# Spreading SyncE's transfers between the tile loads of a mixture-of-experts kernel, and sending the last chunk out in three pieces

## The chip, the cores and the metric

The kernel runs on one core of one Trainium2 chip. The metric is device time in microseconds (us), the median of several runs of the program.

## What is computed

The reference is one block of a network: 16 sequences of 256 tokens with 128 channels. Two parts follow each other, each with a layer norm, a modulation by a condition vector and a gate. The first is a WKV recurrence along time. The second, which matters here, is a mixture of 8 experts of which each token uses two:

```python
logits = x @ gate_w.T
routing_weights, selected = phi_routing(logits)          # two experts for each token
wte = zeros((T, E)).at[arange(T)[:, None], selected].add(routing_weights)
for e in range(E):
    h = silu(x @ w1[e].T) * (x @ w3[e].T)
    out = out + wte[:, e:e + 1] * (h @ w2[e].T)
x = x + gb * out
```

## The kernel before, in words

**Stages.** The 4096 tokens are worked through in 8 chunks of 512 (NCH = 8; a chunk is 4 token tiles of 128, TILES). For each chunk the first half computes the recurrence, the second layer norm, the logits and the routing. GpSimd then scatters each token's row twice, once for each choice, into the DRAM tensor `expert_rows` (line 496), where every expert has a region of its own. The second half is the expert phase: 71 tiles (NT) of 128 rows from `expert_rows`, one after the other, each belonging to one expert.

**One expert tile.** SyncE (SP) reads the tile's row number from a table in SBUF and loads 65 KB from `expert_rows` into one of 8 buffers X (`load_tile`, line 337; RING = 8). TensorE turns the tile (line 635), VectorE splits it into a high and a low part (lines 1328 and 1330), TensorE does the gate and up products (lines 684 to 686), ScalarE the silu (929), VectorE the product (1337), TensorE turns it (693), ScalarE or VectorE copies it (934, 1343), TensorE does the down product (701), ScalarE weighs it (939), and GpSimd scatters the 128 result rows into the DRAM tensor `choice_rows` (line 477, `send`). These steps are interleaved: step s on TensorE is gate and up of tile s, the turn of tile s+1, the turn of the hidden rows of s-1 and down of s-2. On VectorE, step s is: split tile s+1, the product of tile s, then whatever else is due.

**Buffers.** `refill(j)` (line 341) waits until the scatter of tile j-8 has landed (`y_landed`) and loads tile j into the buffer that it had. So SP issues one load per tile, in order, and everything else that SP issues stands between these loads in program order.

**Two tables.** Table 1 gives the tiles 0 to 24 (SURE = 25); they are known full after four chunks. Table 2 gives the other 46 and is made by VectorE in the first steps of the expert phase (`plan_rest`, lines 1201 to 1234). It orders tiles by levels: level 0 has the rows of the first 6 chunks (FIRST_OUT_CHUNKS), the next the rows of 7, the last those of 8. COVERED gives for each level the number of tiles after which all its rows are surely done: 55, 63 and 71. `cnts` holds the rows per expert at each level; `count_rows` (line 1161) takes them from the running counters `base`, which `place` (line 1236) moves on from the counts that TensorE makes in `ranks` (line 552).

**SP's order in the expert phase** (lines 346 to 412): the loads 0 to 23; a wait for `ends_ready`; eight pad writes of 65 KB, which fill up the end of each expert's rows (line 358), each with a register load (357); the read of `gates2`, 1 MB, one DMA (359); loads 24 to 31, with load 25 behind waits for table 2, the pads and the last scatters of rows; loads 32 to 63; a wait for the first 55 tiles' results (`landed`); then the fetches of chunks 0 to 3 at once (`fetch`, line 375: 512 KB, both choices of a chunk, from `choice_rows` into one of 4 slots); loads 64 and 65, fetch 4, the store of chunk 0 (`ship`, line 380), load 66, fetch 5, ship 1, loads 67 to 70; fetch 6 after 63 tiles; ships 2 to 5.

**Output.** VectorE adds each chunk's two choices (`gather`, line 1345), multiplies by the gate (`gate`, 1350) and adds to `xs` (`finish`, 1357). They stand in VectorE's program at fixed steps: `gather(c)` at step 59 + 2c, right behind the product of that step, followed by `gate(c)`; `finish(c)` one step later. A `gather` whose fetch has not landed holds up all of VectorE, the split of the next tile too. The last chunk is worked in two halves (`last_half`, 1362): when all 71 results have landed, SP fetches the first half (408, 256 KB) and ScalarE's queue the second (966, 256 KB); VectorE does three operations on each; each half is then stored (411, 968; 128 KB each).

Of the kernel before, what the change touches and what calls it, by code (L numbers as in the profile page):

```python
# [14 lines left out]
P = 128  # L15
# [14 lines left out]
SURE_CHUNKS = 4  # L30
FIRST_OUT_CHUNKS = 6
HEAD = 2 * RING
SURE = -(-(2 * CHUNK * SURE_CHUNKS - E * (P - 1)) // P)
REST = NT - SURE
LEVELS = NCH - FIRST_OUT_CHUNKS + 1
SEGS = LEVELS * E
COVERED = [(2 * CHUNK * (FIRST_OUT_CHUNKS + n) + E * (P - 1)) // P for n in range(LEVELS)]
FLAT_FROM = COVERED[0] // RING * RING + (RING if COVERED[0] % RING else 0)
YSLOTS = 4
HIGH_COLS = 1024  # L40
ROUNDMAGIC = 12582912.0
# [17 lines left out]
def block_program(nc, x_d, par_d, wproj_d, gatew_d, w1_d, w3_d, w2_d, cT_d, wmod_d, out_d):  # L59
    with ExitStack() as ctx:  # L60
# [21 lines left out]
        def rank_bank(r):  # L82

            at = pBack if isinstance(r, int) and r >= ROUNDS - 2 else pAttn
            return at[:, 0:PAIRT * E], at[:, 128:128 + E]


        ident = sb("ident", [P, P])
# [221 lines left out]
        def _(sp):  # L310
# [34 lines left out]

            sp.wait_ge(S("table1_ready"), 1)
            sp.wait_ge(S("rows_landed"), PAIR_DMAS * SURE_ROUNDS)
            for b in range(RING):
                load_tile(b, b)
            first_loop = SURE // RING  # L350
            with sp.Fori(1, first_loop, 1) as i:
                for b in range(RING):
                    sp.wait_ge(S(f"y_landed{b}"), i * 16)
                    load_tile(i * RING + b, b)
            sp.wait_ge(S("ends_ready"), 1)
            for e in range(E):
                row = sp.value_load(ends_row[0:1, e:e + 1], min_val=e * REGION, max_val=e * REGION + TOKENS)
                sp.dma_start(rows_d[bass.ds(row, P), :], padrow[:]).then_inc(S("pads_landed"), 16)
            sp.dma_start(gates2.rearrange("p b c -> p (b c)"),
                         gates_d[1].rearrange("b c -> (b c)").partition_broadcast(P)).then_inc(S("gates2_loaded"), 16)  # L360

            for j in range(first_loop * RING, (first_loop + 1) * RING):
                if j == SURE:
                    sp.wait_ge(S("table2_ready"), 1)
                    sp.wait_ge(S("dummy_stored"), 16 * RING)
                    sp.wait_ge(S("pads_landed"), 16 * E)
                    sp.wait_ge(S("rows_late"), PAIR_DMAS * (NCH - SURE_CHUNKS) // 2)
                refill(j)
            with sp.Fori(first_loop + 1, NT // RING, 1) as i:
                for b in range(RING):  # L370
                    sp.wait_ge(S(f"y_landed{b}"), i * 16)
                    load_tile(i * RING + b, b)
# [13 lines left out]
                for n in range(j - RING, j):  # L386
                    sp.wait_ge(S(f"y_landed{n % RING}"), 16 * (n // RING + 1))

            landed(COVERED[0])
            for c in range(YSLOTS):  # L390
                fetch(c)
            refill(64)
            refill(65)
            fetch(4)
            ship(0)
            refill(66)
            fetch(5)
            ship(1)
            for j in range(67, NT):
                refill(j)  # L400
            landed(COVERED[1])
            fetch(6)
            ship(2)
            ship(3)
            ship(4)
            ship(5)
            landed(COVERED[2])
            sp.dma_start(ych_both(NCH - 1, 0, HALF), choices(NCH - 1, 0, HALF)).then_inc(S("y_half0"), 16)
            ship(6)
            sp.wait_ge(S("out_half"), 1)  # L410
            sp.dma_start(out_rows[:, -TILES:-HALF, :], xs[:, -TILES:-HALF, :]).then_inc(S("out_stored"), 16)
            sp.wait_ge(S("out_stored"), 16 * (NCH + 1))


        @block.gpsimd
# [96 lines left out]
        def _(pe):  # L512
# [39 lines left out]
            def ranks(r):  # L552

                pe.wait_ge(S("hots_ready"), r + 1)
                if ranks.step is not None:
                    pe.wait_ge(S("x1_ready"), ranks.step)
                w = window(r)
                n = w.stop - w.start
                hv = hots[:, w, :].rearrange("p t e -> p (t e)")
                pRank, pCount = rank_bank(r)  # L560
                pe.matmul(pRank[:, 0:n * E], before[:], hv, start=True, stop=False)
                for d in range(1, n):
                    m = pe.matmul(pRank[:, d * E:n * E], ones[:], hv[:, 0:(n - d) * E], start=False, stop=d == n - 1)
                for t in range(n):
                    m = pe.matmul(pCount, ones[:], hv[:, t * E:(t + 1) * E], start=t == 0, stop=t == n - 1)
                m.then_inc(S("ranks_ready"), 1)
# [205 lines left out]
        def _(act):  # L772
# [190 lines left out]
            act.wait_ge(S("out_ready"), NCH - YSLOTS)  # L963
            for n in range(NT - RING, NT):
                act.wait_ge(S(f"y_landed{n % RING}"), 16 * (n // RING + 1))
            act.dma_start(ych_both(NCH - 1, HALF, TILES), choices(NCH - 1, HALF, TILES)).then_inc(S("y_half1"), 16)
            act.wait_ge(S("out_half"), 2)
            act.dma_start(out_rows[:, -HALF:, :], xs[:, -HALF:, :]).then_inc(S("out_stored"), 16)


        @block.vector
        def _(dve):
# [88 lines left out]
            shift1_(1)  # L1061
            dve.wait_ge(S("edges_ready"), 1)
            dve.wait_ge(S("wdecay_ready"), 2)
            dve.wait_ge(S("tables"), 12)

            def decay_args(c):

# [168 lines left out]
            def place(r):  # L1236

                w = window(r)
                n = w.stop - w.start
                pRank, pCount = rank_bank(r)  # L1240
                dve.wait_ge(S("ranks_ready"), r + 1)
                dve.tensor_tensor(pos[:, w, :], pRank[:, 0:n * E].rearrange("p (t e) -> p t e", e=E),
                                  bc(base[:], 1, n), ALU.add).then_inc(S("pos_ready"), 1)
                dve.wait_ge(S("pos_ready"), r + 1)
                dve.tensor_tensor(base[:], base[:], pCount, ALU.add).then_inc(S("ranks_read"), 1)
                dve.tensor_tensor(hpos[:, :, w, :], hot[:, :, w, :], bc(pos[:, w, :], 1, 2), ALU.mult)\
                    .then_inc(S("hpos_ready"), 1)
# [111 lines left out]
                xc = xs[:, c * TILES:(c + 1) * TILES, :]  # L1359
                dve.tensor_tensor(xc, xc, ych(c, 0), ALU.add).then_inc(S("out_ready"), 1)  # L1360

            def last_half(h):

                k0, k1 = h * HALF, (h + 1) * HALF
                y0, y1 = (ych(NCH - 1, g, k0, k1) for g in range(2))
                xc = xs[:, (NCH - 1) * TILES + k0:(NCH - 1) * TILES + k1, :]
                dve.wait_ge(S(f"y_half{h}"), 16)
                dve.tensor_tensor(y0, y0, y1, ALU.add).then_inc(S("half_step"), 1)
                dve.wait_ge(S("half_step"), h * 2 + 1)
                dve.tensor_tensor(y0, y0, bc(gates2[:, NCH * SEQS - SEQS + h, :], 1, HALF), ALU.mult)\  # L1370
                    .then_inc(S("half_step"), 1)
                dve.wait_ge(S("half_step"), h * 2 + 2)
                dve.tensor_tensor(xc, xc, y0, ALU.add).then_inc(S("out_half"), 1)

            def tile_step(s, b):
                flat = isinstance(s, int)
# [31 lines left out]
            def last_chunk(s):  # L1408

                if s == 0:  # L1410
                    place(ROUNDS - 2)
                elif s == 1:
                    weigh(ROUNDS - 2)
                    count_rows(cnts[:, 1, :], ROUNDS - 1)
                elif s == 2:
                    dve.wait_ge(S("logits_ready"), NCH)
                    dve.tensor_copy(LL[:, 0, TILES:, :],
                                    pLastLogit.rearrange("p (t e) -> p t e", e=E)).then_inc(S("logits_read"), 1)
                    dve.wait_ge(S("logits_read"), NCH)
                    go_last(2)  # L1420
                elif s == 3:
                    go_last(6)
                elif s == 4:
                    go_last(STAGES)
                elif s == RANK_AT:
                    place(ROUNDS - 1)
                elif s == RANK_AT + 1:
                    weigh(ROUNDS - 1)
                    dve.wait_ge(S("ranks_read"), ROUNDS)
                    dve.tensor_copy(ends_row[:], base[0:1, :]).then_inc(S("ends_ready"), 1)  # L1430
                    count_rows(cnts[:, 2, :], ROUNDS).then_inc(S("counted"), 1)
                    dve.wait_ge(S("counted"), 1)

            take_x(0, 0, first=True, src=pFirstXt)
# [11 lines left out]
            with dve.Fori(0, (FLAT_FROM - HEAD) // RING, 1) as i:  # L1446
                for b in range(RING):
                    tile_step(i * RING + (HEAD + b), b)
            dve.wait_ge(S("gates2_loaded"), 16)
            for s in range(FLAT_FROM, NT + 1):  # L1450
                tile_step(s, s % RING)
            finish(FIRST_OUT_CHUNKS)
            for h in range(2):
                last_half(h)


# ---- launch: one core; the host only lays weights out
# [28 lines left out]
```

## Time and profile before

| what | us |
|---|---|
| median of 3 runs (381.50, 381.51, 384.74) | 381.51 |
| the profiled execution, its own time | 382.99 |
| span of the profiled execution | 381.2 |
| TensorE busy in it | 314.6 |
| VectorE busy in it | 263.3 |

The span runs from the first to the last instruction of the profiled execution; its own time is 1.79 us longer. The granted TensorE clock was 0.91 in the mean of the span, where 1.00 is 2.4 GHz and 0.50 is 1.2 GHz. All times in the rows below are from the span's start.

### The profile page before, as it was taken

The numbers are of one execution on the slowest core, as the hardware profiler recorded it, in microseconds if no ns is written. First come the engines' busy times: TensorE is split into PE (matmuls) and PEld (weight loads), VectorE is DVE, ScalarE is ACT, GpSimd is POOL, SyncE is SP. The second block draws the span as 40 slices with busy tenths as digits, with TensorE's granted clock in tenths as the row PEclk, the third lists the DMA queues.
The fourth block names the chain that finished last, engine by engine and source line by source line (L and its number), as shares of the span: only waits on it lengthen the run. The fifth ranks groups of instructions, "written<-read, shape, count | busy, mean of one in ns | idle before, by whom it ended". The sixth has DMA issues, their size and how long they took to land.

```text
span 381.2 us, 7552 instructions
## 1 busy us (share of the span) xinstructions
PE 314.6 (83%) x1765; PEld 244.4 (64%) x1766; DVE 263.3 (69%) x760; ACT 185.4 (49%) x361; POOL 155.8 (41%) x186
## 2 busy tenths in 40 slices
PE   2838677688697776989999869999999999789960
PEld 2414335344363464868888768898888888678850
DVE  3687997998999878766665526566566665277752
ACT  4457798889975645253333313333333334435530
POOL 2082001157757677555675313333333333413440
PEclk9987998698866769999999969999999999989995
DMA  7699106071193142121222431111111111574513
GB/s 242 186 251 389 53 0 111 0 138 50 37 179 104 49 92 65 43 57 56 65 78 70 107 124 42 42 44 53 42 48 49 42 49 50 149 224 119 150 41 110
DMA packets 28905, 36.22 MB, mean 95 GB/s; under 512 B 4765, under 2 KB 21569, under 8 KB 28496
## 3 DMA queue, kind: packets, MB, share of 16 engines
q1 hardware_dynamic: 21712, 18.67, 18.6%
q0 software_dynamic: 6624, 16.86, 16.1%
q10 hardware_dynamic: 544, 0.39, 0.3%
q8 instruction: 11, 0.18, 0.2%
q14 instruction: 14, 0.11, 0.1%
HBM read 24.27 MB, written 12.09 MB: 95 GB/s over the span
## 4 chain that ended last, share of the span: by engine, by line
PE 49%; DVE 17%; issue 10%; ACT 10%; DMA 6%; SPq 3%; POOL 3%; DVEq 0%; ACTq 0%; POOLq 0%
PE bank L701 14%; PE bank L684 7%; PE bank L686 6%; PE bank L685 6%; PE bank L693 6%; DMA hrow<-choice_rows 2%; DMA choice_rows<-arena,X 2%; POOL choice_rows L477 2%; DVE bn L995 2%; PE bank L635 2%; DVE pmax L1070 2%; DVE arena L1087 1%; PE bank L610 1%; PE bank L594 1%; DMA X<-expert_rows 1%
## 5 line engine op out<-in xcount | busy, mean ns | idle before, releaser
L477 POOL DMA_INDIRECT choice_rows<-arena,X x71 | 69.9, 985 | 126.8 <-ACT arena L939 112.3
L701 PE MATMUL bank<-w,arena 128*128 x568 | 77.2, 280 | 1.8 <-DVE xTl L1330 1.0
L939 ACT ACTIVATE arena<-bank,X 128x128 f32<-128x128 f32 x71 | 26.1, 367 | 100.8 <-PE bank L701 100.8
L701 PEld LDWEIGHTS bank<-w,arena 128*128 128x128 f32 x568 | 70.7, 196 | 3.1 <-issue 3.0
L1328 DVE CAST xTh<-bank 128x128 fp32r<-128x128 f32 x71 | 20.6, 291 | 73.2 <-PE bank L635 72.1
L684 PE MATMUL bank<-w13h,xTh 128*128 x142 | 62.9, 443 | 5.6 <-DVE xTl L1330 5.6
L686 PE MATMUL bank<-w13h,xTl 128*128 x142 | 56.6, 398 | 0.0
L685 PE MATMUL bank<-w,xTh 128*128 x142 | 56.6, 398 | 0.0
L929 ACT ACTIVATE arena<-bank 128x512 f32<-128x512 f32 x71 | 42.3, 598 | 28.6 <-PE bank L686 28.5
L1337 DVE TENSOR_TENSOR arena<-arena,bank 128x512 f32<-128x512 f32 x71 | 48.1, 677 | 2.8 <-ACT arena L929 2.5
L693 PE MATMUL bank<-ident,arena 128*128 128x128 f32 x284 | 43.7, 277 | 1.8 <-DVE arena L1343 1.6
L496 POOL DMA_INDIRECT expert_rows<-hrow,slot x32 | 33.5, 1046 | 15.3 <-issue 15.3
L693 PEld LDWEIGHTS bank<-ident,arena 128*128 128x128 f32 x284 | 33.6, 143 | 9.1 <-issue 2.7
L1343 DVE COPY arena<-bank 128x512 f32<-128x512 f32 x56 | 38.2, 682 | 0.0
L533 PE MATMUL bank<-hT,wnow 128*128 128x512 f32 x48 | 30.8, 730 | 7.3 <-DVE arena L1094 4.2
L496 POOL DMA_INDIRECT expert_rows<-hrow,slot_last x32 | 31.2, 974 | 9.6 <-issue 9.4
L684 PEld LDWEIGHTS bank<-w13h,xTh 128*128 128x128 f32 x142 | 27.3, 193 | 9.4 <-issue 6.1
L686 PEld LDWEIGHTS bank<-w13h,xTl 128*128 128x128 f32 x142 | 27.0, 190 | 6.7
L534 PE MATMUL bank<-hT,wprev 128*128 128x512 f32 x48 | 29.9, 709 | 0.0
L685 PEld LDWEIGHTS bank<-w,xTh 128*128 128x128 f32 x142 | 27.3, 192 | 3.2
L468 POOL DMA_DIRECT2D w<-in_w x8 | 7.2, 1057 | 42.6 <-ACT w L887 42.6
L635 PE MATMUL bank<-ident,X 128*128 128x128 f32 x71 | 19.7, 278 | 4.2 <-DMA X<-expert_rows 4.2
(181 smaller groups left out, 461.2 us busy)
## 6 DMA issues: line engine op xcount, KB each, us to landing
X<-expert_rows SPq DMA_DIRECT2D x71, 65.0 KB, 1.9
w13h<-in_w POOLq DMA_DIRECT2D x8, 512.0 KB, 8.2
w<-in_w POOLq DMA_DIRECT2D x8, 512.0 KB, 8.0
hrow<-choice_rows SPq DMA_DIRECT2D x7, 512.0 KB, 5.9
w<-in_w SPq DMA_DIRECT2D x1, 2048.0 KB, 12.0
out<-xs SPq DMA_DIRECT2D x7, 256.0 KB, 4.6
choice_rows<-arena,X POOLq DMA_INDIRECT x71, 2.4
expert_rows<-padrow SPq DMA_DIRECT2D x16, 65.0 KB, 4.2
```

Of the source, the lines that this page charges most:

```text
L477: pool.indirect_dma_start(y_d, bass.IndirectOffsetOnAxis(ap=X[b][:, C:C + 1].bitcast(U32), axis=0), yy[b][:], None, bounds_check=2 * TOKEN ...
L496: pool.indirect_dma_start(rows_d, bass.IndirectOffsetOnAxis(ap=places[:, g, t:t + 1].bitcast(U32), axis=0), hrow[:, q % 2, t // TILES, g, ...
L533: pe.matmul(seq2(dst[:]), wnow[:, n, :], hT[:, buf, :, 1:], start=True, stop=False)
L534: pe.matmul(seq2(dst[:]), wprev[:, n, :], hT[:, buf, :, 0:T], start=False, stop=True).then_inc(S(done), 1)
L684: pe.matmul(dst[b % 2][:], xh, wh, start=True, stop=False)
L685: pe.matmul(dst[b % 2][:], xh, wl, start=False, stop=False)
L686: pe.matmul(dst[b % 2][:], xl, wh, start=False, stop=True).then_inc(S(done), 1)
L693: m = pe.transpose(pHt[:, k * P:(k + 1) * P], hh[b % 2][:, k * P:(k + 1) * P], ident[:])
L701: m = pe.matmul(pY, hhT[b % 2][:, k * P:(k + 1) * P], w2[:, bass.ds(off + k * P, P)], start=k == 0, stop=k == FB - 1)
L929: act.activation(sg[b % 2][:], pGate[b % 2][:], ACT.Silu).then_inc(S("silu_ready"), 1)
L1337: dve.tensor_tensor(hh[b % 2][:], sg[b % 2][:], pUp[b % 2][:], ALU.mult).then_inc(S("h_ready"), 1)
L1343: dve.tensor_copy(hhT[b % 2][:], pHt[:]).then_inc(S("hT_done"), 1)
```

## The change

1. SP's loads up to tile 31 are written out flat. After the loads 8 to 15, SP waits for `ends_ready`; from load 16 to 23 one pad write follows each load; the read of `gates2` is cut into four DMAs of 256 KB behind the loads 28 to 31.
2. From load 56 on SP's order is flat too. The wait for the first 55 tiles stands behind load 62, which itself has waited for the last of them. `fetch` 0, 1, 2, 3, 4 and 5 follow the loads 62, 63, 65, 67, 69 and 70; `ship` 0 and 1 follow the loads 69 and 70 and their fetches.
3. Table 2 has four levels: 24, 28, 30 and 32 token tiles, so COVERED is 55, 63, 67 and 71. The counts at level 30 come from two more matmuls in the last `ranks` and one more VectorE addition in the last `place`. The plan's tensors are 32 columns wide for 24; one more memset on GpSimd at the start.
4. The last chunk goes in three pieces: its first two token tiles once 67 tiles have landed (SP, 256 KB), then one token tile each by SP and by ScalarE's queue when all 71 have landed (128 KB each). VectorE does three operations on each piece, and each piece is stored by itself (128, 64 and 64 KB).

```diff
+FLAT_TO = 4 * RING
+GATE_PARTS = 4
-LEVELS = NCH - FIRST_OUT_CHUNKS + 1
+LEVEL_TILES = [TILES * FIRST_OUT_CHUNKS, TILES * (NCH - 1), TILES * NCH - TILES // 2, TILES * NCH]
+LEVELS = len(LEVEL_TILES)
-COVERED = [(2 * CHUNK * (FIRST_OUT_CHUNKS + n) + E * (P - 1)) // P for n in range(LEVELS)]
+COVERED = [(2 * P * n + E * (P - 1)) // P for n in LEVEL_TILES]
+FETCH_AFTER = {62: (0,), 63: (1,), 65: (2,), 67: (3,), 69: (4,), 70: (5,)}
...
+            for j in range(RING, HEAD):
+                refill(j)
+            sp.wait_ge(S("ends_ready"), 1)
+            for j in range(HEAD, HEAD + E):
+                refill(j)
+                pad(j - HEAD)
+            for j in range(HEAD + E, FLAT_TO):
                 if j == SURE:
                     sp.wait_ge(S("table2_ready"), 1)
                     sp.wait_ge(S("dummy_stored"), 16 * RING)
                     sp.wait_ge(S("pads_landed"), 16 * E)
                     sp.wait_ge(S("rows_late"), PAIR_DMAS * (NCH - SURE_CHUNKS) // 2)
                 refill(j)
-            with sp.Fori(first_loop + 1, NT // RING, 1) as i:
+                if j >= FLAT_TO - GATE_PARTS:
+                    load_gates2(j - (FLAT_TO - GATE_PARTS))
+            with sp.Fori(FLAT_TO // RING, FLAT_FROM // RING, 1) as i:
...
-            landed(COVERED[0])
-            for c in range(YSLOTS):
-                fetch(c)
-            refill(64)
-            refill(65)
-            fetch(4)
-            ship(0)
-            refill(66)
-            fetch(5)
-            ship(1)
-            for j in range(67, NT):
+            for j in range(FLAT_FROM, NT):
                 refill(j)
+                if j == COVERED[0] + RING - 1:
+                    landed(COVERED[0])
+                for c in FETCH_AFTER.get(j, ()):
+                    fetch(c)
+                if j >= NT - 2:
+                    ship(j - (NT - 2))
             landed(COVERED[1])
             fetch(6)
             ship(2)
             ship(3)
             ship(4)
+            landed(COVERED[2])
+            sp.dma_start(ych_both(NCH - 1, 0, HALF), choices(NCH - 1, 0, HALF)).then_inc(S("y_part0"), 16)
             ship(5)
-            landed(COVERED[2])
-            sp.dma_start(ych_both(NCH - 1, 0, HALF), choices(NCH - 1, 0, HALF)).then_inc(S("y_half0"), 16)
             ship(6)
-            sp.wait_ge(S("out_half"), 1)
+            sp.wait_ge(S("out_part"), 1)
             sp.dma_start(out_rows[:, -TILES:-HALF, :], xs[:, -TILES:-HALF, :]).then_inc(S("out_stored"), 16)
-            sp.wait_ge(S("out_stored"), 16 * (NCH + 1))
+            landed(COVERED[3])
+            sp.dma_start(ych_both(NCH - 1, HALF, HALF + 1), choices(NCH - 1, HALF, HALF + 1)).then_inc(S("y_part1"), 16)
+            sp.wait_ge(S("out_part"), 2)
+            sp.dma_start(out_rows[:, -2:-1, :], xs[:, -2:-1, :]).then_inc(S("out_stored"), 16)
+            sp.wait_ge(S("out_stored"), 16 * (NCH + 2))
...
+                if isinstance(r, int) and r == ROUNDS - 1:
+                    for t in range(HALF):
+                        pe.matmul(pHalf, ones[:], hv[:, t * E:(t + 1) * E], start=t == 0, stop=t == HALF - 1)
...
+                if isinstance(r, int) and r == ROUNDS - 1:
+                    dve.tensor_tensor(cnts[:, 2, :], cnts[:, 1, :], pHalf, ALU.add)
...
-            for h in range(2):
-                last_half(h)
+            last_part(0, 0, 0, HALF)
+            last_part(1, 1, HALF, HALF + 1)
+            last_part(2, 1, HALF + 1, TILES)
```

`last_part` is `last_half` for the token tiles k0 to k1 of the chunk. On ScalarE's queue the fetch and the store of the second half become those of the last token tile alone.

## Rows read from the trace of the kernel before

**Rows 1.** Page: span; busy time, share of the span and instructions by engine
```profile
span 381.2 us, 7552 instructions
PE 314.6 (83%) x1765; PEld 244.4 (64%) x1766; DVE 263.3 (69%) x760; ACT 185.4 (49%) x361; POOL 155.8 (41%) x186
```

**Rows 2.** Waits, 144 to 382 us: us in total, times, longest
```profile
PE bank L684 <- DVE xTl L1330: 5.6, 3, 4.0
PE bank L635 <- DMA X<-expert_rows: 4.2, 1, 4.2
```

**Rows 3.** Timeline of TensorE: start, us, line, [idle before <- releaser]
```profile
214.94 0.27 PE L635 MATMUL bank<-ident,X 128*128 128x128 f32 x1
216.29 0.48 PE L684 MATMUL bank<-w13h,xTh 128*128 x1
222.10 0.47 PE L635 MATMUL bank<-ident,X 128*128 128x128 f32 x1 [4.15 <-DMA X<-expert_rows]
...
240.14 0.48 PE L684 MATMUL bank<-w13h,xTh 128*128 x1
...
328.22 0.48 PE L684 MATMUL bank<-w13h,xTh 128*128 x1
...
335.35 0.50 PE L684 MATMUL bank<-w13h,xTh 128*128 x1 [4.04 <-DVE xTl L1330]
...
342.67 0.48 PE L684 MATMUL bank<-w13h,xTh 128*128 x1
```

**Rows 4.** Timeline of SP's queue: issues, merged where neighbours are alike
```profile
208.04 8.08 SPq L358 DMA_DIRECT2D expert_rows<-padrow  x8
216.16 0.43 SPq L359 DMA_DIRECT2D arena<-gate_scratch  x1
```

**Rows 5.** The chain that ended last: start, us, what
```profile
206.76 0.34 SPq L339
...
217.47 4.58 DMA X<-expert_rows
...
324.04 2.62 DMA choice_rows<-arena,X
...
327.46 0.34 SPq L339
...
328.26 4.98 DMA hrow<-choice_rows
...
372.59 3.75 DMA hrow<-choice_rows
```

**Rows 6.** Windows: stretch, length, busy of five engines, PEclk, DMA, GB/s
```profile
165.00:175.00 10.00, 8.24 (x52) 6.76 (x51) 5.54 (x21) 5.61 (x9) 4.81 (x6) 1.00 0.21 60
222.10:227.60 5.50, 5.50 (x21) 4.88 (x22) 1.78 (x4) 0.96 (x2) 0.98 (x1) 0.52 0.11 26
240.00:328.00 88.00, 88.00 (x591) 78.06 (x590) 53.95 (x123) 31.52 (x65) 30.41 (x31) 1.00 0.17 47
```

**Rows 7.** Fetches of line 378: us from issue to landing, seven of them
```profile
DMA to landing us min/median/max: 3.9/5.9/7.7
```

**Rows 8.** Page, DMA issues: out<-in, queue, count, KB each, us to landing
```profile
X<-expert_rows SPq DMA_DIRECT2D x71, 65.0 KB, 1.9
out<-xs SPq DMA_DIRECT2D x1, 128.0 KB, 1.8
```

**Rows 9.** Timeline of VectorE around the first fetch and at the end
```profile
327.70 0.68 DVE L1337 TENSOR_TENSOR arena<-arena,bank 128x512 f32<-128x512 f32 x1
...
333.27 0.69 DVE L1348 TENSOR_TENSOR hrow<-hrow 128x512 f32<-128x512 f32 x1 [4.89 <-DMA hrow<-choice_rows]
...
378.53 0.42 DVE L1373 TENSOR_TENSOR xs<-xs,hrow 128x256 f32<-128x256 f32 x1
```

**Rows 10.** Timeline: four matmuls for a count, and a 128x128 operation of VectorE
```profile
163.66 0.24 PE L565 MATMUL bank<-hots,ones 128*128 128x8 bf16 x4
...
215.25 0.29 DVE L1328 CAST xTh<-bank 128x128 fp32r<-128x128 f32 x1 [1.03 <-PE bank L635]
```

More of the change, by code:

```diff
@@ L84, in rank_bank @@
             at = pBack if isinstance(r, int) and r >= ROUNDS - 2 else pAttn
-            return at[:, 0:PAIRT * E], at[:, 128:128 + E]
+            return at[:, 0:PAIRT * E], at[:, 128:128 + E], at[:, 144:144 + E]
         ident = sb("ident", [P, P])
@@ L347, in _, with pad, load_gates2 @@
             sp.wait_ge(S("rows_landed"), PAIR_DMAS * SURE_ROUNDS)
[L348 to L356, printed above, removed]
+            for j in range(RING):
+                load_tile(j, j)
+            def pad(e):
                 row = sp.value_load(ends_row[0:1, e:e + 1], min_val=e * REGION, max_val=e * REGION + TOKENS)
                 sp.dma_start(rows_d[bass.ds(row, P), :], padrow[:]).then_inc(S("pads_landed"), 16)
-            sp.dma_start(gates2.rearrange("p b c -> p (b c)"),
-                         gates_d[1].rearrange("b c -> (b c)").partition_broadcast(P)).then_inc(S("gates2_loaded"), 16)
-            for j in range(first_loop * RING, (first_loop + 1) * RING):
+            def load_gates2(n):
+                part = B // GATE_PARTS
+                sp.dma_start(gates2[:, n * part:(n + 1) * part, :].rearrange("p b c -> p (b c)"),
+                             gates_d[1, n * part:(n + 1) * part].rearrange("b c -> (b c)").partition_broadcast(P))\
+                    .then_inc(S("gates2_loaded"), 16)
+            for j in range(RING, HEAD):
[5 more added lines that the diff above has]
+            for j in range(HEAD + E, FLAT_TO):
                 if j == SURE:
@@ L559, in ranks @@
                 hv = hots[:, w, :].rearrange("p t e -> p (t e)")
-                pRank, pCount = rank_bank(r)
+                pRank, pCount, pHalf = rank_bank(r)
                 pe.matmul(pRank[:, 0:n * E], before[:], hv, start=True, stop=False)
@@ L965, in _ @@
                 act.wait_ge(S(f"y_landed{n % RING}"), 16 * (n // RING + 1))
-            act.dma_start(ych_both(NCH - 1, HALF, TILES), choices(NCH - 1, HALF, TILES)).then_inc(S("y_half1"), 16)
-            act.wait_ge(S("out_half"), 2)
-            act.dma_start(out_rows[:, -HALF:, :], xs[:, -HALF:, :]).then_inc(S("out_stored"), 16)
+            act.dma_start(ych_both(NCH - 1, HALF + 1, TILES), choices(NCH - 1, HALF + 1, TILES)).then_inc(S("y_part2"), 16)
+            act.wait_ge(S("out_part"), 3)
+            act.dma_start(out_rows[:, -1:, :], xs[:, -1:, :]).then_inc(S("out_stored"), 16)
         @block.vector
@@ L1063, in _ @@
             dve.wait_ge(S("wdecay_ready"), 2)
-            dve.wait_ge(S("tables"), 12)
+            dve.wait_ge(S("tables"), 9 + LEVELS)
             def decay_args(c):
@@ L1239, in place @@
                 n = w.stop - w.start
-                pRank, pCount = rank_bank(r)
+                pRank, pCount, pHalf = rank_bank(r)
                 dve.wait_ge(S("ranks_ready"), r + 1)
+                if isinstance(r, int) and r == ROUNDS - 1:
+                    dve.tensor_tensor(cnts[:, 2, :], cnts[:, 1, :], pHalf, ALU.add)
                 dve.tensor_tensor(pos[:, w, :], pRank[:, 0:n * E].rearrange("p (t e) -> p t e", e=E),
@@ L1360, in finish, with last_part @@
                 dve.tensor_tensor(xc, xc, ych(c, 0), ALU.add).then_inc(S("out_ready"), 1)
-            def last_half(h):
-                k0, k1 = h * HALF, (h + 1) * HALF
+            def last_part(n, h, k0, k1):
                 y0, y1 = (ych(NCH - 1, g, k0, k1) for g in range(2))
                 xc = xs[:, (NCH - 1) * TILES + k0:(NCH - 1) * TILES + k1, :]
[L1367 to L1373, printed above, removed]
+                dve.wait_ge(S(f"y_part{n}"), 16)
+                dve.tensor_tensor(y0, y0, y1, ALU.add).then_inc(S("part_step"), 1)
+                dve.wait_ge(S("part_step"), n * 2 + 1)
+                dve.tensor_tensor(y0, y0, bc(gates2[:, NCH * SEQS - SEQS + h, :], 1, k1 - k0), ALU.mult)\
+                    .then_inc(S("part_step"), 1)
+                dve.wait_ge(S("part_step"), n * 2 + 2)
+                dve.tensor_tensor(xc, xc, y0, ALU.add).then_inc(S("out_part"), 1)
             def tile_step(s, b):
@@ L1430, in last_chunk @@
                     dve.tensor_copy(ends_row[:], base[0:1, :]).then_inc(S("ends_ready"), 1)
-                    count_rows(cnts[:, 2, :], ROUNDS).then_inc(S("counted"), 1)
+                    count_rows(cnts[:, 3, :], ROUNDS).then_inc(S("counted"), 1)
                     dve.wait_ge(S("counted"), 1)
@@ L1448, in _ @@
                     tile_step(i * RING + (HEAD + b), b)
-            dve.wait_ge(S("gates2_loaded"), 16)
+            dve.wait_ge(S("gates2_loaded"), 16 * GATE_PARTS)
             for s in range(FLAT_FROM, NT + 1):
```

## The prediction, made blind

> **What bounds the kernel now.** I read the page first: TensorE is busy for 314.6 of 381.2 us [rows 1], more than any other engine. Then the waits of the expert phase: TensorE has two long ones, 4.2 us for a tile load and 4.0 us for VectorE's split [rows 2]. Then its timeline, by the first gate matmul (line 684) of each step. From 240.14 to 328.22 us are 31 steps, 2.841 us each [rows 3], with TensorE busy throughout [rows 6]. So a step costs 2.84 us and TensorE sets it; only what makes it stand still can be won. There are two such places and the tail.
>
> *Stall A.* The load of tile 23 is issued at 206.76 and the next at 217.47 [rows 5]; between them stand the eight pads with their register loads and the read of gates2 (208.04 to 216.59) [rows 4]. Undisturbed it would have been 206.76 + 2.84 = 209.60, so it is 7.87 us late, and it lands after 4.58 us [rows 5] where a load's median is 1.9 [rows 8]. A load normally has slack: tile 23 landed at about 206.76 + 1.9 = 208.7 and was turned at 214.94 [rows 3], 6.2 us later. 7.87 + 2.7 - 6.2 is 4.3: the turn of tile 24 comes at 222.10 where 217.78 was due [rows 3]. The whole loss is more: six steps from 216.29 to 240.14 are 23.85 us for 17.05 [rows 3], **6.8 us**. Right after the wait the granted clock is 0.52, close to the lower level of 1.2 GHz [rows 6]; that is the other 2.5.
>
> *Stall B.* The load of tile 63 goes out at 327.46, and four fetches follow from 328.26 [rows 5]. `gather(0)` stands in VectorE's program behind the product that ended at 328.38 and starts at 333.27 [rows 9], when fetch 0 has landed 4.98 us after its issue [rows 5]. VectorE stands, the split behind it is late, and TensorE with it (idle 4.04 us before 335.35) [rows 3]. Three steps from 328.22 to 342.67 are 14.45 us for 8.52 [rows 3]: **5.9 us**, 4.3 of waiting (335.35 for 331.06) and 1.6 at a low clock.
>
> *Tail.* The last fetches start at 372.59, the first lands after 3.75 us [rows 5], VectorE works from then to 378.95 [rows 9], the store takes 1.8 [rows 8].
>
> **The change, part by part.** All is reckoned on the profiled execution (382.99 us; span 381.2) and then moved to the median, 381.51, by the same difference.
>
> *Pads and gates between the loads.* Load 16 follows `ends_ready` now, which VectorE gives in step 6, while load 16 needs tile 8's landing, four steps later; that wait is hidden. A pad is a register load and an issue: 8.08 us for eight is 1.0 us each [rows 4], and a load with its register load takes SP 0.8 us (the landing at 324.04 + 2.62 = 326.66 to the issue at 327.46 [rows 5]) and 0.34 for the issue. Together 2.15 us in a step of 2.84, so SP keeps pace. The 65 KB of a pad move beside the next load; the 6.2 us of slack hide that. Load 25 waits for the last pad: this one follows load 23 at 207.1 + 1.0 = 208.1 and a pad is as big as a tile load, so it is down by about 210 to 212, and load 25 is due at 209.60 + 2.84 = 212.4. The other things that it waits for, table 2, the dummy rows and the last scatters of rows, are done before that too, the scatters by the least: they end with the step in which load 23 goes out. A quarter of gates2 costs SP 0.43 us [rows 4] and at most some 4 us of queue before the next load, again inside the slack. If that cover were gone, each microsecond over 6.2 would cost one. I take stall A to vanish whole: **-6.8**. Bounds: nothing gained, if the load of tile 25 found a new wait of 7.9 us; -6.8 at best. I stay at the upper end, as no row between the loads comes near the slack.
>
> *The fetches.* Load 62 waits for tile 54 and goes out one step ahead of load 63: 327.46 - 2.84 = 324.62. The waits for 55 tiles are then met. The next issue after a load came 0.80 us later [rows 5], with a loop's end between; so fetch 0 goes out at about 325.3 for 328.26. Its landing: seven fetches took 3.9 to 7.7 us [rows 7], the least where nothing was queued behind, and fetch 0 took 4.98 with three behind it [rows 5]. Alone it should be near 3.9: landing at 329.2. VectorE reaches `gather(0)` at 328.4. From gather's start to the first matmul took 335.35 - 333.27 = 2.08 us [rows 3, 9], so 331.3 where 331.06 is due: 0.2 lost. With 4.98 it is 330.3, 332.4: 1.3 lost. A wait this short did not lower the clock elsewhere: from 165 to 175 us TensorE was idle for 1.76 us and the granted clock stayed at 1.00 [rows 6]. I take 0.6, as load 63 and the scatters share the transfer: **-5.9 + 0.6 = -5.3**. The next in line: fetch 1 out at 328.0 is needed at 334.1 (two steps on), fetch 2 after load 65 at about 333.7, needed at 339.8; fetch 3 at 339.3, needed at 345.4; each has some 6 us, which a fetch of 3.9 or 4.98 us keeps to, and one of 7.7 does not. Fetch 4 and 5 have more or as much, and `out_ready` has come for both. The loads behind a fetch are late by at most its 3.9 us, within 6.2. So nothing follows, but the margins are small (about 1 to 2 us).
>
> *Fourth level.* Two more matmuls of the kind that took 0.24 us for four [rows 10] are 0.1 us in a step that hands on the work to the last routing, the rest (one VectorE addition, plan operations on 32 columns for 24, a memset) lies in idle time of VectorE and GpSimd: **+0.1**, from 0 to 0.3.
>
> *Tail.* Tile 66 is scattered four steps before the last one, so the first piece's 256 KB are fetched, added and stored before the last rows land; SP then only waits. Fetch 128 KB twice for 256 KB twice plus the store of chunk 6 (256 KB), which has now gone ahead. No row has 128 KB loads; the nearest are 65 KB in 1.9 us and a 128 KB store in 1.8 [rows 8], from above 3.75 [rows 5]. I take 2.4: -1.35 (bounds 0 and -1.85). VectorE does six operations as before, on 128 columns for 256: from the landing at 376.34 to 378.95 is 2.6 us; a 128x128 operation took 0.29 [rows 10], six with 0.03 between are 1.9: -0.7 (bounds -0.5 and -0.8). The last store is 64 KB for 128: -0.1 (0 to -0.2). **-2.2**, from -0.5 to -2.9.
>
> The Trainium skill (*DMA: Bandwidth & Descriptors*, section *Anatomy of one DMA — SWDGE (gpsimd) path*) fits a transfer as about 2.0 us fixed plus bytes over 436 GB/s. By it 512 KB would take an estimated 3.2 us, and the rest at stall B would be 0 instead of 0.6; the trace's least, 3.9 [rows 7], is slower, and I go by that. The same rule speaks against cutting transfers up, each piece paying the fixed part, though here the last two run side by side.
>
> *Sum.* -6.8 - 5.3 + 0.1 - 2.2 = **-14.2**: 382.99 becomes 368.8 for the profiled execution, and the median 381.51 - 14.2 = **367.3 us**. With the terms' bounds (0.2 to 1.3 left of B, the tail -2.9 to -0.5, the level 0 to 0.3) the likeliest case reaches from 366.1 to 369.9.
>
> **Rivals.**
> 1. *Stall B stays in part.* Fetch 0 lands late, or fetch 1, 2 or 3 after its gather, as SP's queue now alternates loads, fetches and ships, and the wait is long enough to lower the clock. Speaks for it: small margins, and fetches of 5.3 to 7.7 us. Against: those stood in bursts. Price: 1.3 us of waiting and 1.6 to 2.5 at a low clock for the 0.6 taken: 369.6 to 370.5, say 370.
> 2. *Stall A only halved*: load 25 finds the pads not down, as the last was issued one step before. For it: in the burst pads and gates made a load take 4.58 us [rows 5]. Against: the pads are spread over 23 us. Price 3.4: 370.7.
> 3. *The fourth level gives nothing*: that the change doesn't do what it says. The last scatters or the ScalarE queue set the end and the small fetches take their 3.75 us too. Then the tail gives 0.7 at most: 368.8.
> 4. *Slower.* TensorE would work without a pause through the places of both stalls, from the first steps of the expert phase at some 155 us to about 355 us; the longest such stretch in the rows is 88 us at 1.00 [rows 3, 6]. If the chip lowered the clock in so long a stretch, a step would take 2.84 / 0.52 = 5.5 us for 2.84. The point from which it decides: 14.2 / 2.6 = 5.5 steps at the low level eat the whole gain. If it held for the last 33 steps, the time would be 367 + 33 x 2.6 = 453 us. For it only that no row excludes it; against, that in the expert phase the low level stands behind the waits of over 4 us [rows 3, 6]. The Trainium skill (*TensorE: Matmul & The Clock Gate*, *Part 1: The HAM clock gate (the "warmup" mystery)*) has it that the default state is the throttled one and activity releases it, and that a peak-current limit acts only with three busy cores of a die. By that rule this rival falls away; the trace agrees as far as it goes.
>
> **How the numbers follow.** Likeliest case 0.66, rival 1 0.17, rival 2 0.06, rival 3 0.07, rival 4 0.02, other losses that leave less than 1% 0.02. A measurement of this kernel tells about 1% from no change, 3.8 us. All but the last two are faster by far more: 0.96 faster, 0.02 the same, 0.02 slower. The range takes in the likeliest case's own, rival 3 and most of rivals 1 and 2: 365.8 to 370.8, somewhat below 366.1 for a B that leaves nothing.
>
> **What would show it.** TensorE's steps at 2.84 us without a break through 217 to 240 us; the loads 23 and 24 three microseconds apart; a wait of VectorE for fetch 0 below 1.5 us and the granted clock at 1.00 from about 155 us to the last tile; the last y rows down about 12 us earlier (at some 360.5), and 6.4 us from there to the end where it was 8.6. The prediction is wrong if TensorE shows an idle time of over 2 us in the expert phase, if loads land after their turn is due, or if the clock falls between the steps.

## The result, and the profile after

| | before | changed |
|---|---|---|
| median of the runs, us | 381.50 (4 runs, 379.44 to 384.74) | 370.49 (4 runs, 369.56 to 371.88) |
| profiled execution, us | 382.99 | 369.56 |
| its span, us | 381.2 | 367.8 |

The ratio is 0.9736, with a 95% interval from 0.9692 to 0.9781: faster by some 10.1 us (8.4 to 11.7), where 14.2 were forecast. 0.9736 of 381.5 is 371.4 us, outside the stated range (365.8 to 370.8); the changed kernel's own median lies just inside. The two profiled executions differ by 13.4 us, much more than the medians. Where the 13.4 come from first, then why a usual pair of runs differs by less.

The page of the changed kernel, part 1:

```profile
span 367.8 us, 7537 instructions
PE 308.0 (84%) x1767; PEld 239.1 (65%) x1768; DVE 263.7 (72%) x764; ACT 185.4 (50%) x361; POOL 156.6 (43%) x187
```

The waits from 144 to 382 us (total us, times, longest), for [rows 2]:

```profile
PE bank L698 <- DVE xTl L1346: 1.5, 2, 1.1
...
DVE hrow L1364 <- DMA hrow<-choice_rows: 0.9, 1, 0.9
```

Line 698 is line 684 of before. TensorE's wait for a tile load is gone from the list, that for the split is 1.5 us where it was 5.6, and its longest, 1.1, stands ahead of the second expert tile, as one did before. The granted clock (after the busy times in this row of the windows) and SP's queue through the place of stall A, for [rows 4, 6]:

```profile
155.00:350.90 195.90, 193.40 (x1296) 170.42 (x1295) 127.28 (x310) 76.24 (x152) 82.98 (x85) 1.00 0.29 83
```

```profile
207.11 0.34 SPq L343 DMA_DIRECT2D X<-expert_rows  x1
208.20 0.35 SPq L357 DMA_DIRECT2D expert_rows<-padrow  x1
209.92 11.86 SPq L343 DMA_DIRECT2D X<-expert_rows  x5
221.82 0.43 SPq L361 DMA_DIRECT2D arena<-gate_scratch  x1
224.10 0.33 SPq L343 DMA_DIRECT2D X<-expert_rows  x1
```

Load 24 follows load 23 by 2.8 us, where it was 10.7, and TensorE's steps run at 2.84 us through it. Stall B, in VectorE's and TensorE's timeline, for [rows 3, 9]:

```profile
321.66 0.48 PE L698 MATMUL bank<-w13h,xTh 128*128 x1
...
322.68 0.69 DVE L1364 TENSOR_TENSOR hrow<-hrow 128x512 f32<-128x512 f32 x1 [0.86 <-DMA hrow<-choice_rows]
...
324.76 0.49 PE L698 MATMUL bank<-w13h,xTh 128*128 x1
```

Step 60, the step of `gather(0)`, takes 324.76 - 321.66 = 3.10 us, 0.26 over 2.84. The tail, in the chain that ended last and in the timeline:

```profile
358.09 2.37 DMA choice_rows<-arena,X
360.54 2.57 DMA hrow<-choice_rows
```

```profile
364.64 0.29 DVE L1388 TENSOR_TENSOR xs<-xs,hrow 128x128 f32<-128x128 f32 x1
364.96 0.38 ACTq L982 DMA_DIRECT2D out<-xs  x1
```

The two fetches land after 2.57 and 3.0 us, where they took 3.75 and 4.3, and VectorE is done 1.8 us after the first. The last store is issued at 364.96 and lands after 1.6 us, at 366.6. But the span ends at 367.8. What stands in between is at the block's end, in the instructions of its line (count, ns of one as min/median/max, first and last start in us):

```profile
L64 POOLq DRAIN  x1: 9693/9693/9693, 357.9 to 357.9; - x1
...
L64 SPq DRAIN  x1: 7/7/7, 366.7 to 366.7; - x1
L64 SPq EVENT_SEMAPHORE  x1: 17/17/17, 367.7 to 367.7; - x1
```

DRAIN is the instruction with which each engine finishes its work at the end of the block. GpSimd's runs from 357.9, beside its last scatter (358.09), for 9.69 us to 367.6, and only then do the engines meet. SP was there at 366.7. Before, the same rows read:

```profile
L60 POOLq DRAIN  x1: 9693/9693/9693, 370.1 to 370.1; - x1
...
L60 SPq DRAIN  x1: 7/7/7, 381.0 to 381.0; - x1
```

It was over at 379.8, while SP's last wait lasted until 381.0: the drain lay hidden. So from the last scatter's issue to the end it is 367.8 - 358.1 = 9.7 us for 381.2 - 370.3 = 10.9: 1.2 won, for 2.2 forecast. The last rows were down at 358.09 + 2.37 = 360.5 us, as the prediction's sign had it, but from there to the end it was 7.3 us and not 6.4.

The account of the two profiles: stall A -6.8, stall B -5.93 + 0.26 = -5.7, tail -1.2, hundredths of the other steps -0.2, and +0.4 ahead of the expert phase: -13.4 to the rounding. The last term is the start of the first gate matmul of the expert phase, at 142.40 before and at 142.83 in the changed kernel:

```profile
142.40 0.48 PE L684 MATMUL bank<-w13h,xTh 128*128 x1
```

```profile
142.83 0.48 PE L698 MATMUL bank<-w13h,xTh 128*128 x1
```

### The profile page after: what moved, and what is told of

The parts are those of the page before. It is cut to its first block, busy times and chain, and to the rows that moved or that the text cites. A ratio compares the mean times of both kernels' runs of the same rounds, so it can differ in the third digit from the quotient of the medians.

```text
span 367.8 us, 7537 instructions
## 1 busy us (share of the span) xinstructions
PE 308.0 (84%) x1767; PEld 239.1 (65%) x1768; DVE 263.7 (72%) x764; ACT 185.4 (50%) x361; POOL 156.6 (43%) x187
## 4 chain that ended last, share of the span: by engine, by line
PE 60%; DVE 18%; ACT 9%; issue 7%; DMA 2%; POOL 1%; SPq 0%; DVEq 0%; ACTq 0%; POOLq 0%
PE bank L715 17%; PE bank L698 8%; PE bank L699 8%; PE bank L700 8%; PE bank L707 8%; DVE bn L1009 2%; PE bank L649 2%; DVE pmax L1084 2%; PE bank L624 1%; DVE arena L1101 1%; ACT xn L808 1%; PE bank L608 1%; PE bank L544 1%; DMA wmod<-in_wmod 1%; ACT w L901 1%
## 5 line engine op out<-in xcount | busy, mean ns | idle before, releaser
L715 PE MATMUL bank<-w,arena 128*128 x568 | 75.5, 276 | 1.8 <-DVE xTl L1346 1.0
L715 PEld LDWEIGHTS bank<-w,arena 128*128 128x128 f32 x568 | 69.0, 192 | 3.1 <-issue 3.0
L707 PE MATMUL bank<-ident,arena 128*128 128x128 f32 x284 | 42.8, 273 | 1.9 <-DVE arena L1359 1.7
L507 POOL DMA_INDIRECT expert_rows<-hrow,slot_last x32 | 32.1, 1002 | 9.9 <-issue 9.9
L596 PE MATMUL bank<-ident,xn 128*128 128x128 f32 x28 | 6.4, 370 | 21.1 <-DVE xn L1039 21.1
## 6 DMA issues: line engine op xcount, KB each, us to landing
w<-in_w SPq DMA_DIRECT2D x1, 2048.0 KB, 12.4
```

The costliest lines, as they stand in the source:

```text
L507: pool.indirect_dma_start(rows_d, bass.IndirectOffsetOnAxis(ap=places[:, g, t:t + 1].bitcast(U32), axis=0), hrow[:, q % 2, t // TILES, g, ...
L707: m = pe.transpose(pHt[:, k * P:(k + 1) * P], hh[b % 2][:, k * P:(k + 1) * P], ident[:])
L715: m = pe.matmul(pY, hhT[b % 2][:, k * P:(k + 1) * P], w2[:, bass.ds(off + k * P, P)], start=k == 0, stop=k == FB - 1)
```

## The experiments

Intervals are of the ratio to the kernel before, which ran beside each on the same chip. A step is counted by its first gate matmul, and a loss is what the steps take over 2.84 us each.

**1. The changed kernel once more.** No edit.

> The changed kernel once more, unaltered, in more rounds. The two profiled executions differ by 13.4 us (span 381.2 to 367.8): 6.8 at stall A, 5.7 at stall B, 1.35 in the tail, and 0.4 us given back ahead of the expert phase. The medians differed by 11.0 only. Theory 1 (one profile of a kernel whose executions differ by over 1% was taken as its usual time; the gain itself is 12 to 13.5 us): the ratio to before is 0.965 to 0.969. Theory 2 (the change costs 2 to 3 us somewhere that the one profile of the changed kernel didn't show): the ratio stays at 0.971 to 0.975.

Measured: 368.89 us (6 runs, 368.22 to 369.96) for 381.34 (21 runs, 378.18 to 383.26); ratio 0.9668 (0.9632 to 0.9704), or 12.7 us. The ratio is the one of theory 1, and those of theory 2 lie outside the interval. The first four pairs had shown 10.1 us; both intervals hold only for ratios of 0.969 to 0.970, some 11.6 us. The kernel before spreads by 5 us from run to run, and one profile of it may lie anywhere in that.

**2. Pads and gates alone.** The kernel before with SP's order up to tile 31 as in the change.

> The kernel before with part 1 of the change alone (pads and the read of gates2 between the loads). If stall A is worth what the step times say: TensorE's steps run at 2.84 us through it, and the time falls by 6.8 us (ratio 0.982). If half of a stall comes back later, 3 to 4 us (0.991).

Measured: ratio 0.9809 (0.9757 to 0.9860), 7.3 us (5.3 to 9.3). No step from 8 to 59 is odd but step 12 (3.16 us, as in every kernel here). The term of 6.8 us stands.

**3. The fetches alone.** The kernel before with SP's order from load 56 on as in the change.

> The kernel before with part 2 alone (the fetches between loads 62 and 70). Stall A stays (6.8 us over its steps), stall B shrinks from 5.9 to about 0.3 us: the time falls by 5.7 us (ratio 0.985). If stall B went only because stall A's removal had shifted the phase of the work, it stays at 3 us or more and the ratio is over 0.992.

Measured: 378.26 us, ratio 0.9917 (0.9880 to 0.9955): 3.2 us, with 1.7 to 4.6 in the interval; 5.7 isn't. Stall A is there as before (7.0 us over steps 23 and 24), so removing it isn't what shrinks stall B: step 60 took 3.62 us, 0.8 over, where the rival asked for 3 or more. The ratio is just at the rival's bound all the same. Both had the wrong size for what the old order costs; experiment 4 has the reason.

**4. The fourth level and the three pieces alone.**

```diff
-LEVELS = NCH - FIRST_OUT_CHUNKS + 1
+LEVEL_TILES = [TILES * FIRST_OUT_CHUNKS, TILES * (NCH - 1), TILES * NCH - TILES // 2, TILES * NCH]
...
-            for h in range(2):
-                last_half(h)
+            last_part(0, 0, 0, HALF)
+            last_part(1, 1, HALF, HALF + 1)
+            last_part(2, 1, HALF + 1, TILES)
```

> The kernel before with parts 3 and 4 alone (fourth level, three pieces). From the last scatter's issue to the end 9.6 us instead of 10.8: the time falls by 1.0 to 1.4 us (ratio 0.9965), if the end is set by GpSimd's drain of 9.69 us behind its last scatter. If the drain plays no part, by 2.2 us (0.994). Up to the first expert tile it shows what the fourth level costs in the front: nothing if the 0.4 us were chance, 0.4 us and more if they are the level's.

Measured: ratio 0.9978 (0.9945 to 1.001), 0.8 us, with anything from none to 2.1 inside the interval: the runs alone hardly tell 1.2 from 2.2. The profile does. From the last scatter (370.71) to the end of the span (380.4) are 9.7 us, and SP is done 1.1 us before GpSimd's drain. The first tile came at 145.71, 3.3 us later than in the profile of before. That isn't the level's: over all, nine profiles with the fourth level have it at 142.7 in the mean and four without at 142.5.

Its stall B is the instructive one. TensorE's timeline:

```profile
331.37 0.48 PE L695 MATMUL bank<-w13h,xTh 128*128 x1
...
337.36 0.49 PE L695 MATMUL bank<-w13h,xTh 128*128 x1 [2.91 <-DVE xTl L1343]
...
340.22 0.48 PE L695 MATMUL bank<-w13h,xTh 128*128 x1
```

and the windows behind the wait:

```profile
334.80:341.00 6.20, 3.64 (x23) 3.19 (x24) 4.85 (x10) 1.62 (x4) 1.12 (x1) 1.00 0.75 279
```

The order of SP is that of before, four fetches in a burst, but fetch 0 lands after 3.7 us (4.98 before), TensorE waits 2.91 us (4.04), and the clock stays at 1.00: step 60 loses 3.15 us and the next none. In experiment 2, which has the old order too, fetch 0 also landed after 3.7 us, but the wait was 3.15 us and the clock fell (0.76 from 327 to 334 us):

```profile
327.57 0.50 PE L693 MATMUL bank<-w13h,xTh 128*128 x1 [3.15 <-DVE xTl L1339]
```

```profile
327.00:334.00 7.00, 6.43 (x30) 5.49 (x31) 4.25 (x10) 2.16 (x4) 0.42 (x2) 0.76 0.78 238
```

Steps 60 to 62 lost 5.0. So the same stall costs 3.15, 5.0 or 5.9 us in three profiles; the prediction had read it from the dearest. In the two where the clock fell, the steps behind the long one lost 1.6 us; in the third they lost nothing.

**5. Without the last two pieces.** It leaves out the experts' part of the last two token tiles (the 256 tokens of the last sequence), which are stored as they stand.

```diff
-            sp.dma_start(ych_both(NCH - 1, HALF, HALF + 1), choices(NCH - 1, HALF, HALF + 1)).then_inc(S("y_part1"), 16)
-            sp.wait_ge(S("out_part"), 2)
-            sp.dma_start(out_rows[:, -2:-1, :], xs[:, -2:-1, :]).then_inc(S("out_stored"), 16)
+            sp.dma_start(out_rows[:, -2:, :], xs[:, -2:, :]).then_inc(S("out_stored"), 16)
...
-            last_part(1, 1, HALF, HALF + 1)
-            last_part(2, 1, HALF + 1, TILES)
```

> The changed kernel without the last two pieces: the last two token tiles are stored without the experts' part, right when the 71 results have landed. Theory 1 (GpSimd's drain, 9.69 us from its last scatter, sets the end): last scatter to the end stays at 9.7 us although SP has done about 4 us earlier. Theory 2 (the end is set by the last piece's fetch, additions and store): 9.7 falls to about 5.5 us.

ScalarE's fetch and store of the last token tile are gone too. Measured, one execution: last scatter at 357.96, end at 367.7, 9.7 us. The block's end:

```profile
L64 POOLq DRAIN  x1: 9697/9697/9697, 357.7 to 357.7; - x1
...
L64 SPq DRAIN  x1: 7/7/7, 362.1 to 362.1; - x1
```

SP is there 5.3 us before GpSimd and the end doesn't move. That the drain sets the end is shown.

**6. The last two pieces in one.**

```diff
-            sp.dma_start(ych_both(NCH - 1, HALF, HALF + 1), choices(NCH - 1, HALF, HALF + 1)).then_inc(S("y_part1"), 16)
+            sp.dma_start(ych_both(NCH - 1, HALF, TILES), choices(NCH - 1, HALF, TILES)).then_inc(S("y_part1"), 16)
             sp.wait_ge(S("out_part"), 2)
-            sp.dma_start(out_rows[:, -2:-1, :], xs[:, -2:-1, :]).then_inc(S("out_stored"), 16)
+            sp.dma_start(out_rows[:, -HALF:, :], xs[:, -HALF:, :]).then_inc(S("out_stored"), 16)
...
-            last_part(1, 1, HALF, HALF + 1)
-            last_part(2, 1, HALF + 1, TILES)
+            last_part(1, 1, HALF, TILES)
```

> The changed kernel with the last two pieces in one (one fetch of 256 KB, three operations on 256 columns, one store of 128 KB, all by SP). Its own path is longer than that of the two single token tiles by about 0.3 us, which is less than the 0.8 to 1.15 us that SP stands idle before the drain ends. Theory 1 (drain): last scatter to end stays at 9.7 us, the ratio at 0.967. Theory 2: 10.0 us or more.

Measured: ratio 0.9674 (0.9588 to 0.9760); last scatter 357.23, end 366.9, again 9.7 us, with SP done at 365.4. The third piece buys nothing.

**7. The pads in one burst again, the gates still apart.**

```diff
             for j in range(HEAD, HEAD + E):
                 refill(j)
-                pad(j - HEAD)
+            for e in range(E):
+                pad(e)
```

> The changed kernel with its eight pads in one burst behind load 23, the quarters of gates2 left apart. SP is held for 8.8 us. If a load's slack is 6.2 us as reckoned: load 24 goes out about 7.4 us late, TensorE waits 1 to 2.5 us once and the clock stays up, so one or two odd steps with 1 to 2.5 us over. If the read of gates2 was not needed for stall A: the whole 6.8 us come back.

Measured, one execution, in TensorE's timeline:

```profile
214.08 0.48 PE L699 MATMUL bank<-w13h,xTh 128*128 x1
...
216.53 0.33 PE L650 MATMUL bank<-ident,X 128*128 128x128 f32 x1 [0.79 <-DMA X<-expert_rows]
...
218.16 0.49 PE L699 MATMUL bank<-w13h,xTh 128*128 x1
```

The step takes 4.08 us, 1.24 over, and no other is odd. Load 24 went out 10.2 us behind load 23, 7.4 later than its turn, and the slack of 6.2 hid all but this. The clock stayed at 1.00 from 216.5 to 222 us. By difference the other 5.6 us of stall A are those of the read of gates2 behind the pads: there load 24 was issued 0.5 us later still and landed after 4.58 us where it took 1.8 here, and behind the longer wait the clock was at 0.52 [rows 6].

**8. gates2 in one DMA of 1 MB behind load 31** (`GATE_PARTS = 1`).

> The changed kernel with gates2 read by one DMA of 1 MB behind load 31. It takes some 5.7 us and the next load goes out 2.8 us behind it: load 32 lands 3 us late at most, inside the slack of 6.2 us, so no odd step. If cutting it in four was needed, a step around tile 32 is longer by 1 us and more.

Measured, one execution: no odd step at 24 to 40. Two later ones are longer, by 0.2 us at step 67 and 0.1 at 69; their tiles had landed in time, and what made them so isn't shown. It is the place of the read that mattered, not the cutting.

**9. Fetch 0 ahead of load 62.**

```diff
-FETCH_AFTER = {62: (0,), 63: (1,), 65: (2,), 67: (3,), 69: (4,), 70: (5,)}
+FETCH_AFTER = {63: (1,), 65: (2,), 67: (3,), 69: (4,), 70: (5,)}
...
             for j in range(FLAT_FROM, NT):
-                refill(j)
                 if j == COVERED[0] + RING - 1:
                     landed(COVERED[0])
+                    fetch(0)
+                refill(j)
```

> The changed kernel with fetch 0 ahead of load 62 instead of behind it, so 0.6 us earlier. In four profiles with the new order fetch 0 took 3.9 to 4.1 us or so and step 60 was longer by 0 to 0.8 us. Theory: step 60 is then at 2.84 us, 0.1 to 0.3 us gained, too little for the medians; load 62 lands up to 4 us later, inside its slack, so no other odd step. Rival: the load behind the fetch is late and a new odd step of 1 us and more appears at 61.

Measured: ratio 0.9637 (0.9585 to 0.9689); every step from 13 to 70 is 2.84 us within 0.03. The order of the change lost nothing at step 60 in four profiles, 0.10 and 0.26 us in two and 0.53, 0.62 and 0.78 in three, so this one profile fits the theory and doesn't prove it. The runs can't tell it from the changed kernel.

**10. TensorE kept busy in the front.** Results of the added matmuls are overwritten unread.

```diff
+            def fill():
+                for _ in range(4):
+                    pe.matmul(pXn2[:, 0:P], ones[:], ones[:], start=True, stop=True)
```

> The changed kernel with four idle matmuls (128 columns, results overwritten) at three places of every chunk's step ahead of the expert phase, where TensorE stands waiting. Over ten profiles the first expert tile's gate matmul came between 140.25 and 145.71 us whatever the kernel; after it every kernel's time was fixed within 1 us or so. Theory 1 (the granted clock of the front is what differs between executions, 0.83 to 0.85 in its mean): the clock of the front rises to 0.95 and more, the first tile comes at 138 to 141 us and the spread of the runs falls from 1.7 us to under 1. Theory 2 (something else moves the front): clock up, but the time and its spread as before, or 1 to 3 us longer by the added work.

Measured: the edit failed at what it was for. The windows of this kernel and of the changed one:

```profile
20.00:144.00 124.00, 93.33 (x427) 56.75 (x428) 107.94 (x328) 91.02 (x173) 54.86 (x60) 0.81 0.43 105
```

```profile
20.00:144.00 124.00, 90.11 (x356) 52.23 (x357) 110.07 (x339) 91.96 (x174) 58.65 (x63) 0.82 0.45 110
```

0.81 and 0.82: the clock didn't rise. The first tile came at 148.62, later than in any other profile, and the time was 372.18 us (ratio 0.972, 0.967 to 0.977), with 5.5 us between the runs. So neither theory was tried: what moves the front remains open. Four short matmuls at three places didn't hold the clock there. The premise of theory 1 was also too narrow. From the start to the first tile the clock was 0.81 to 0.90 in the other thirteen profiles: 0.81 with the latest first tile (145.71), 0.87 with the earliest (140.25), but 0.90 with one at 141.41 and 0.83 with ones at 141.64 and at 143.52. So a lower clock goes with a longer front only loosely, and doesn't by itself put them in order.

**11. Parts 1 and 2 without parts 3 and 4.**

> Parts 1 and 2 of the change together, without the fourth level and the three pieces. If the parts add up: 12.6 us of the whole less 1.2 to 1.5 of the tail, a ratio of 0.970 to 0.972, and from the last scatter to the end 10.9 to 11.2 us instead of 9.7. If the first comparison's 10 us were right and the tail was worth 2, the ratio is 0.975 or more.

Measured: ratio 0.9710 (0.9660 to 0.9760), 11.1 us, with 11.3 us from the last scatter to the end and 0.5 us over in step 60. Parts 1 and 2 alone give most of the gain. In experiments 2 and 3, which have the old tail too, the last stretch is 11.2 us each; with the 10.9 of the kernel before, the new tail's 9.7 win 1.2 to 1.6.

**12. Experiments 6 and 9 together.**

> The changed kernel with the last two pieces in one and fetch 0 ahead of load 62. By the drain and by the steps seen in the runs with each alone: step 60 at 2.84 us, last scatter to end 9.7 us, so the changed kernel's time less 0 to 0.5 us; ratio 0.964 to 0.969, which the runs can't tell from the changed kernel's 0.967. If the two edits got in each other's way: a new odd step between 60 and 71, or over 9.8 us from the last scatter.

Measured: 368.72 us, ratio 0.9649 (0.9594 to 0.9703); no odd step, 9.7 us from scatter to end. It is as fast as the changed kernel in its best comparison (0.9668) with one transfer, three VectorE operations and one store fewer.

## Why the prediction was off

*The bound and the places of the loss* were right. TensorE's step of 2.84 us sets the pace, and the only things won were two waits and the tail.

*Stall A, -6.8.* Right, in the traces (6.8, 6.9 and 7.0 us in three profiles that have it, none in ten that don't) and in the runs (7.3). What was not told apart there: the pads alone cost 1.2, the read of gates2 behind them the rest (experiment 7, by difference). The slack of 6.2 us per load held as reckoned. Of rival 2 nothing was seen.

*Stall B, -5.9 + 0.6.* This is the term that failed most: 5.3 us forecast, 3.2 (1.7 to 4.6) in the runs of experiment 3. The 0.6 for what remains was about right (0 to 0.8). The 5.9 was the cost in one execution. It rested on fetch 0 landing after 4.98 us and on a clock that fell behind the wait. The same burst landed in 3.7 us in two other profiles, and the three losses are 5.9, 5.0 and 3.15. Their mean is 4.7; less the 0.8 left in experiment 3's profile that is 3.9, inside its interval. The prediction bounded what would be left, and took what would go as known, from a single row. It also read its least fetch, 3.9 us, as one with nothing queued behind; that one went out at 343.46, and a store followed at 343.86. It is no measure of what the burst costs, whose first fetch has been as quick (3.7). As a forecast for fetch 0 in the new order it was near: 4.1 us.

*The tail, -2.2.* Sized by transfers and operations, and these came nearly so: fetch 2.6 (2.4 taken), six operations 1.8 (1.9), store 1.6 (1.7). But the end passed over to GpSimd's drain, which had 1.2 us to spare before and isn't in the sum; 1.2 us were won in the two profiles, 1.2 to 1.6 over all. Experiments 4, 5 and 6 show it. The profile of before had the row. Rival 3, "the fourth level gives nothing", was right in that something else set the end, but that was neither the last scatters nor ScalarE's queue. The level lets the first piece go early; the cutting of the rest in two is without effect (experiment 6).

*+0.1 for the fourth level.* Steps 0 to 12 take the same times in both kernels, within 0.04 us each and 0.03 together. It is nothing.

*From the profiled execution to the median, "by the same difference".* This step failed too. The first expert tile starts between 140.25 (experiment 7) and 145.71 us (experiment 4) in thirteen profiles whose front differs in next to nothing:

```profile
140.25 0.48 PE L699 MATMUL bank<-w13h,xTh 128*128 x1
```

```profile
145.71 0.48 PE L695 MATMUL bank<-w13h,xTh 128*128 x1
```

From there to the last tile, seven profiles that lose at most 0.3 us in steps 13 to 70 take 207.0 to 207.5 us. So between profiles up to 5.5 us arise in the front, and with the old order up to 2.8 more at stall B. Together that is enough for the 5 us between the runs of the kernel before; that the runs differ for these reasons is inferred, as only one of them has a trace. The prediction said that a measurement tells 1% from no change, and then gave a range whose upper end was 3.5 us from its value, with the term of stall B at full size in it. With 4.7 for the old stall B less 0.3, and 1.2 for the tail, the sum is 6.8 + 4.4 + 1.2 = 12.4. Experiment 1 measured 12.7, and the parts by their own runs add up to 7.3 + 3.2 + 0.8 = 11.3 (experiments 2 to 4). The first comparison, 10.1 (8.4 to 11.7), is lower than the sum by 2.3 us, which no step accounts for: it may be the draw of the fronts, and that isn't shown.

*The rivals.* The slower one, a clock that falls in a long unbroken stretch, is gone: 195.9 us at 1.00. By the Trainium skill (*TensorE: Matmul & The Clock Gate*, *Part 1: The HAM clock gate (the "warmup" mystery)*) the throttled state is the default and activity releases it; the trace agrees in this stretch. Rival 1, a stall B that stays in part with a low clock behind it, wasn't seen: of nine profiles with the new order three have 0.5 to 0.8 us over at step 60, within the likeliest case's bounds, and none a low clock there.

The Trainium skill's fit (*DMA: Bandwidth & Descriptors*, section *Anatomy of one DMA — SWDGE (gpsimd) path*), which is for GpSimd's path, gives an estimate of 2.3 us for 128 KB. The two fetches here, on SP's and ScalarE's queues and at the same time, took 2.6 and 3.0. The cutting of the last half gained nothing for another reason than the fixed part of a transfer: the drain set the end (experiment 6).

## What to carry to other kernels

In a queue that issues the loads of a pipeline, reckon the slack of one load (from landing to use) and let nothing stand between two loads that holds or delays them longer. Here 8 us of small transfers cost 1.2 and a 1 MB read behind them 5.6 more. A stall's price from one profile is one draw: where a transfer's time and the clock behind the wait go into it, look for the same stall in other profiles or give it a range. Before shortening a tail, look what every engine does at the block's end: the next one to finish, here GpSimd's drain with its last indirect DMA, is the floor.

## What the runs showed of the hardware

- GpSimd's DRAIN at the block's end lasted 9.69 to 9.70 us in all fourteen profiles, from 0.2 us ahead of the start of the last indirect DMA's row; it was as long where the other engines were done 5.3 us before it (experiment 5). What sets its length isn't shown.
- Behind waits of TensorE of 4.15, 4.04 and 3.15 us the granted clock fell (0.52 in the 5.5 us behind the first, close to the level of 1.2 GHz; 0.76 in the mean of 7 us around the last). Behind one of 2.91 and one of 0.79 us it stayed at 1.00.
- 512 KB fetches with the same three behind them landed in 3.7, 3.7 and 4.98 us.
- The front, up to the first expert tile at 140.25 to 145.71 us, differed by 5.5 us between thirteen executions, with TensorE's clock at 0.81 to 0.90 in its mean; why, the runs don't show.
